# Attention with a channel gate on eight cores: two transposes taken over by DMA, one sum on x put later, and one diagonal block moved from the end into the seventh group

**Profile.** One profiled execution on the slowest core, in us unless ns is written; L12 is line 12 of the kernel. 1 busy time (PEld: TensorE's weight loads), 2 busy tenths in 40 slices (PEclk: granted clock), 3 DMA queues, 4 the chain that ended last, 5 costly groups with the idle time before them and its releaser, 6 DMA issues.

```text
span 413.6 us, 6688 instructions; the slowest of 8 cores (405.4 to 413.6 us)
## 1 busy us (share of the span) xinstructions
PE 390.7 (94%) x2098; PEld 190.8 (46%) x2098; DVE 342.6 (83%) x589; ACT 279.3 (68%) x634; POOL 107.9 (26%) x158
## 2 busy tenths in 40 slices
PE   5988999999999999999999999999999999999790
PEld 0234445444445545455554455444444456555450
DVE  3969976788988989999999999998998954687536
ACT  3996687786877787686877777886568753276100
POOL 2845621221221313131313131342222112121000
PEclk9999999999999999999999999999999999999867
DMA  8995952344353444444444444499769865468505
GB/s 208 249 116 97 151 98 48 56 76 78 59 89 57 79 74 69 86 75 78 72 81 78 77 78 77 83 176 171 137 123 151 149 109 103 78 106 164 164 0 203
DMA packets 59605, 43.70 MB, mean 106 GB/s; under 512 B 44913, under 2 KB 45233, under 8 KB 59570
## 3 DMA queue, kind: packets, MB, share of 16 engines
q0 software_dynamic: 13392, 24.39, 35.2%
q1 hardware_dynamic: 46178, 18.89, 23.0%
HBM read 6.43 MB, written 2.10 MB: 21 GB/s over the span
## 4 chain that ended last, share of the span: by engine, by line
PE 66%; DVE 12%; ACT 9%; issue 7%; DMA 5%; ACTq 0%; SPq 0%; DVEq 0%; POOLq 0%
PE ps L1186 31%; PE ps L1211 24%; PE ps L1228 6%; DVE cacc L955 3%; DMA zsum<-e_ring 3%; DVE weight L975 3%; ACT e_ring L776 2%; DMA store<-xt 2%; DVE t_ring L918 2%; PE ps L1192 2%; ACT keep L661 1%; ACT eh_ring L771 1%; ACT store L732 1%; DVE el_ring L926 1%; DVE store L1114 1%
## 5 line engine op out<-in xcount | busy, mean ns | idle before, releaser
L622 POOL DMA_DIRECT2D zsum<-e_ring x93 | 81.1, 875 | 249.3 <-ACT e_ring L776 245.6
L1186 PE MATMUL ps<-xh 128*128 128x512 f16 (+3 forms) x288 | 104.7, 364 | 2.6 <-ACT store L732 1.5
L732 ACT ACTIVATE store<-ps,nbias 128x512 f32<-128x512 f32 x128 | 86.5, 678 | 30.0 <-DVE weight L975 28.9
L1186 PE MATMUL ps<-xh,xl 128*128 128x512 f16 (+3 forms) x288 | 104.7, 364 | 0.0
L1186 PE MATMUL ps<-xl,xh 128*128 128x512 f16 (+3 forms) x288 | 104.7, 364 | 0.0
L918 DVE SCALAR_TENSOR_TENSOR t_ring<-ps,shift 128x512 f32<-128x512 f32 x104 | 71.4, 687 | 40.0 <-PE ps L1186 30.8
L771 ACT ACTIVATE eh_ring<-t_ring 128x512 f16<-128x512 f32 x104 | 65.4, 629 | 57.0 <-DVE t_ring L918 46.5
L975 DVE SCALAR_TENSOR_TENSOR weight<-store,rz_row,weight 128x512 f32<-128x512 f32 x120 | 89.6, 746 | 1.1
L1211 PE MATMUL ps<-eh_ring,xTh 128*128 128x512 f16 x208 | 80.1, 385 | 0.5 <-DVE el_ring L926 0.4
L1211 PE MATMUL ps<-eh_ring,xTl 128*128 128x512 f16 x208 | 80.3, 386 | 0.0
L1211 PE MATMUL ps<-el_ring,xTh 128*128 128x512 f16 x208 | 80.3, 386 | 0.0
(11 more groups left out here) (126 smaller groups left out, 339.6 us busy)
## 6 DMA issues: line engine op xcount, KB each, us to landing
zsum<-e_ring POOLq DMA_DIRECT2D x93, 256.0 KB, 3.5
store<-xt SPq DMA_DIRECT2D x8, 512.0 KB, 9.6
store<-xq SPq DMA_DIRECT2D x4, 512.0 KB, 8.9
out<-store SPq DMA_DIRECT2D x7, 256.0 KB, 2.1
keep<-keep SPq DMA_TRANSPOSE x24, 3.8
out<-store SPq DMA_DIRECT2D x2, 128.0 KB, 1.9
xh<-xTh SPq DMA_TRANSPOSE x8, 3.4
xl<-xTl SPq DMA_TRANSPOSE x6, 3.8
```

The source lines that it names most:

```text
L622: nc.gpsimd.dma_start(zsum[:, z_copy[v], cols(tile.blk)], e_ring[:, v % E_SLOTS, :], accum_op=ALU.add).then_inc(z_added[v % E_SLOTS], 16)
L732: nc.scalar.activation(store[:, tile.o % EXP_SLOTS, :], ps[:, tile.bank, :], ACT.Exp, bias=nbias[:, n:n + 1], scale=float(2.0 ** (-2 * XS) ...
L1186: last = nc.tensor.matmul(wide(ps[:, slot, new:]), a[:, tile.row, k, :], channels(c, k, tile.blk * TPB + len(kept), TPB - len(kept)), star ...
```

**Starting point.**

| what | value |
|---|---|
| time, median of 3 runs | 412.64 us (412.59 to 413.79) |
| profiled execution's own time | 415.75 us |
| span of the profiled execution, slowest core (core 0) | 413.6 us |
| spans of cores 1 to 7 | 405.8, 411.5, 405.4, 406.3, 408.8, 409.0, 409.3 us |
| mean granted TensorE clock, core 0 / core 3 | 0.980 / 0.990 |
| busy: PE / DVE / ACT / POOL | 390.7 / 342.6 / 279.3 / 107.9 us |
| chain that ended last: PE / DVE / ACT / DMA | 66% / 12% / 9% / 5% |
| accumulating DMAs into `zsum` | 93, 256 KB each, median 3.5 us to landing |

**Computes.**

```python
mu = jnp.mean(x, axis=1, keepdims=True)               # x: (4, 256, 64, 64)
var = jnp.var(x, axis=1, keepdims=True)
x_norm = (x - mu) * jax.lax.rsqrt(var + EPS)
x_flat = x_norm.reshape(B, C, H * W)                  # (4, 256, 4096)
correlation = jnp.einsum('bcn,bcm->bnm', x_flat, x_flat)
attn = jax.nn.softmax(correlation, axis=-1)
context = jnp.einsum('bcm,bnm->bcn', x_flat, attn).reshape(B, C, H, W)
s = jnp.mean(context + x, axis=(2, 3))
h = jax.nn.relu(s @ w1.T + b1)
cw = jax.nn.sigmoid(h @ w2.T + b2)
out = x + gamma * (context * cw[:, :, None, None])
```

**Patch.** The tiles of diagonal block 2 stand in the seventh group (index 6): two of them between the tiles of column block 5 and two between those of column block 2. The own part now ends with the last pair and diagonal block 3. `Z_LATE` is 4, so all four sums of the last block come from the rings, and the end's lists are closer together. The low parts of the first two key blocks are transposed by DMA, and the last of the eight sums on x and its copy stand behind the tile with index 3.

```diff
-LATE = (2, 3)
+SPARE = 2
+SPARE_AT = ((6, 5), (6, 2))
+LAST = 3
...
+            amid = (g, blk) in SPARE_AT
             for t in range(GROUP):
+                if amid:
+                    u = SPARE_AT.index((g, blk)) * GROUP + t
+                    add("direct", SPARE * TPB + u, SPARE, u, True, u == 0, u == TPB - 1)
...
+            if (g, blk) == SPARE_AT[1]:
+                accs.append(SPARE)
...
-        if p == len(pairs) - 1:
-            for t in range(TPB):
-                add("direct", LATE[0] * TPB + t, LATE[0], t, True, t == 0, t == TPB - 1)
-            accs.append(LATE[0])
...
-    OWN0 = TILES - 3 * TPB
+    OWN0 = TILES - 2 * TPB
...
-    Z_LATE = 3
+    Z_LATE = 4
...
-        SUMMED = [0, 0, 9]
-        WHOLE = [0, 2, 9, 11]
-        GATHERED = [4, 6, 11]
-        OWNED = [4, 6, 11]
-        SPREAD = [5, 7, 12]
-        NORMALISED = [5, 7, 12]
+        SUMMED = [0, 0, 5]
+        WHOLE = [0, 2, 5, 6]
+        GATHERED = [3, 6, 8]
+        OWNED = [3, 6, 8]
+        SPREAD = [4, 7, 9]
+        NORMALISED = [4, 7, 9]
...
-                if i < 2:
-                    continue
                 wait_apart(sp, (xTl_done, TPB * (i + 1)))
                 sp.dma_start_transpose(xl[:, n:n + TPB].rearrange("p t k j -> p (t k) j"),
-                                       xTl[:, n:n + TPB, :].rearrange("p t c -> p (t c)")).then_inc(xl_across[i - 2], 16)
+                                       xTl[:, n:n + TPB, :].rearrange("p t c -> p (t c)")).then_inc(xl_across[i], 16)
...
-            def low(i):
-                act.wait_ge(turned_ps, i + 1)
-                for k in range(CH):
-                    nc.scalar.copy(channels(xl, k, prepared[i] * TPB, TPB), wide(ps[:, ACC + k, :])).then_inc(xl_done, 1)
...
-            low(0)
...
-            low(1)
-            row_of_x()
...
+                if tile.k == SUMS_AT + 1:
+                    row_of_x()
...
-            turned_low(0)
-            sums_x(NB - 1).then_inc(xs_ps, 1)
...
-            turned_low(1)
...
+                if k == SUMS_AT:
+                    sums_x(NB - 1).then_inc(xs_ps, 1)
```

More of the change, by code:

```diff
@@ L97, in tile_order @@
                 unit.update({(g * GROUP + t, pair): slot for pair, slot in kept})
-                add("other", QT + g * GROUP + t, blk, t, blk < QB, t == 0, t == GROUP - 1, kept=tuple(kept), taken=taken)
+                add("other", QT + g * GROUP + t, blk, t, blk < QB, t == 0, t == GROUP - 1, kept=tuple(kept), taken=taken,
+                    acc=int(amid))
+            if (g, blk) == SPARE_AT[1]:
+                accs.append(SPARE)
             if blk < QB:
@@ L131, in tile_order @@
     for t in range(TPB):
-        add("direct", LATE[1] * TPB + t, LATE[1], t, True, t == 0, t == TPB - 1)
-    accs.append(LATE[1])
+        add("direct", LAST * TPB + t, LAST, t, True, t == 0, t == TPB - 1)
+    accs.append(LAST)
     return tiles, accs, flips, pairs
@@ L158, in attention_gate_kernel @@
     GROUPS = OTHERS // PER_GROUP
-    OWN0 = TILES - 3 * TPB
+    OWN0 = TILES - 2 * TPB
+    GROUP_AT = [tile.k for tile in others if tile.o % PER_GROUP == 0]
     SIDE0 = OWN0 - TPB
@@ L170, in attention_gate_kernel @@
     turns = [[p for p in range(PAIRS) if pairs[p][0] == i] for i in range(QB)]
-    PAIR_AT = [PAIR0] + [PAIR0 + (p + 1) * TPB for p in range(1, PAIRS)] + [OWN0 + TPB]
-    AFTER = PAIR_AT[1:PAIRS - 1] + [OWN0, OWN0 + 2 * TPB]
-    assert PAIR_AT[PAIRS - 2] == SIDE0 and PAIR_AT[PAIRS - 1] == OWN0 and len(AFTER) == PAIRS
+    PAIR_AT = [PAIR0] + [PAIR0 + (p + 1) * TPB for p in range(1, PAIRS + 1)]
+    assert PAIR_AT[PAIRS - 2] == SIDE0 and PAIR_AT[PAIRS - 1] == OWN0
     ZF = sum(1 for own in turns if own)
@@ L198, in attention_gate_kernel @@
         else:
-            at_step.setdefault(AFTER[tile.pair] + tile.t // 2, []).append(tile)
+            at_step.setdefault(PAIR_AT[tile.pair + 1] + tile.t // 2, []).append(tile)
     for tile in flips:
-        at_step.setdefault(AFTER[tile.pair] + (TPB + tile.t) // 2, []).append(tile)
+        at_step.setdefault(PAIR_AT[tile.pair + 1] + (TPB + tile.t) // 2, []).append(tile)
     assert [c.cx for k in sorted(at_step) for c in at_step[k]] == list(range(len(by_v) + len(flips)))
@@ L238, in attention_gate_kernel @@
         s_early = weight[:, QB * BLK // 2:QB * BLK // 2 + 2 * BLK]
-        s_mem = [keep[:, u * TPB:(u + 1) * TPB, :].rearrange("p s n -> p (s n)") for u in range(2)]
+        s_late = keep[:, TPB:2 * TPB, :].rearrange("p s n -> p (s n)")
+        s_spare = [keep[:, 12:14, :].rearrange("p s n -> p (s n)"), keep[:, 6, :], keep[:, 7, :]]
         fold_f32 = keep[:, 0:2 * BLK // KEEP_COLS, :].rearrange("p s n -> p (s n)").rearrange("p (u n) -> p u n", u=2)
@@ L349, in attention_gate_kernel @@
         row_in = sem("row_in")
-        xl_done = sem("xl_done")
         xh_across = [sem(f"xh_across{i}") for i in range(NB)]
-        xl_across = [sem(f"xl_across{i}") for i in range(2, NB)]
+        xl_across = [sem(f"xl_across{i}") for i in range(NB)]
         dchain = sem("dchain")
         wide_done = sem("wide_done")
-        turned_ps = sem("turned_ps")
         wide_ps = sem("wide_ps")
@@ L420, in attention_gate_kernel @@
         HELD_BACK = [0, 2, 4, 6, 8, 9, 9, 10, 10, 11, 11, 12, 12, 13, 13, 14, 14]
-        SUMMED = [0, 0, 9]
-        WHOLE = [0, 2, 9, 11]
-        GATHERED = [4, 6, 11]
-        OWNED = [4, 6, 11]
-        SPREAD = [5, 7, 12]
-        NORMALISED = [5, 7, 12]
+        SUMMED = [0, 0, 5]
[4 more added lines that the diff above has]
+        NORMALISED = [4, 7, 9]
         CHUNKS = [0, 1, 2, 3, 4, 8]
+        SUMS_AT = 3
         PREPARED_AT = {3: 4, 6: 5, 9: 6, 11: 7}
@@ L484, in copies_by, with mirrored @@
             return copied[tile.k + 1]
[L486 to L492, removed]
+        def mirrored(blk, t):
+            if blk == SPARE:
+                return s_spare[t][:, 0:(TPB - 1 - t) * P]
+            at = t * (TPB - 1) - t * (t - 1) // 2
+            return (s_early if blk in EARLY else s_late)[:, at * P:(at + TPB - 1 - t) * P]
         def cols(blk):
@@ L740, in keep_scores @@
                 act.wait_ge(sub_done, tile.v + 1)
-                if tile.blk == LATE[1] and tile.t == 0:
-                    act.wait_ge(fold_low, FOLDS)
                 if tile.t < TPB - 1:
                     later = slice((tile.t + 1) * P, BLK)
-                    to = mirrored(tile)[:, mirror_at(tile.t) * P:mirror_at(tile.t + 1) * P]
-                    nc.scalar.copy(to, ps[:, tile.bank, later]).then_inc(copy_done, 1)
+                    nc.scalar.copy(mirrored(tile.blk, tile.t), ps[:, tile.bank, later]).then_inc(copy_done, 1)
             def fold_exps(tile):
@@ L1056, in _ @@
                     normalise(prepares(tile))
-                w = tile.o if tile is not None and tile.o is not None else k - PAIR0 + OTHERS
+                w = k - PAIR0 + OTHERS if k >= PAIR0 else -1 if tile.o is None else tile.o
                 if 0 <= w - W_LAG < OTHERS - W_LAG:
@@ L1149, in free_bank @@
                     pe.wait_ge(sub_done, before.v + 1)
[L1151 to L1160, removed]
             def scores(tile):
@@ L1168, in scores @@
                     pe.wait_ge(xh_across[place[tile.blk]], 16)
[L1169 to L1172, removed]
+                    pe.wait_ge(xl_across[place[tile.blk]], 16)
                 slot = tile.bank
@@ L1175, in scores @@
                     kept = [keep[:, unit, tile.t * P:(tile.t + 1) * P] for _, unit in tile.taken]
-                    copies = copied[tile.k - tile.o % PER_GROUP]
+                    copies = copied[GROUP_AT[tile.o // PER_GROUP]]
                 else:
-                    at = [mirror_at(u) + tile.t - u - 1 for u in range(tile.t if tile.pair is None else 0)]
-                    kept = [mirrored(tile)[:, a * P:(a + 1) * P] for a in at]
+                    kept = [mirrored(tile.blk, u)[:, (tile.t - u - 1) * P:(tile.t - u) * P]
+                            for u in range(tile.t if tile.pair is None else 0)]
                     copies = copied[tile.k]
@@ L1310, in _ @@
             with pe.If_ne(search, 0):
-                pe.wait_ge(xl_done, CH * 2)
                 with pe.Fori(0, NB):
```

**Estimate beforehand.** TensorE was taken to set the pace, except ACT at the start and one late DMA at the end; 7 + 1 + 0.5 = 8.5 us on core 0, some 9 to 10 off 412.64, gave 403 us (398.5 to 407).

**Outcome.** New time over old: 0.9877, so faster.

The changed kernel takes 409.29 us (median of 5 runs, 408.27 to 410.20), the kernel before, on the same chip, 413.79 us (5 runs, 412.59 to 415.42). The ratio is 0.9877, with an interval from 0.9837 to 0.9917: 1.2% faster, where 2.3% was forecast (the two medians alone give 0.989). The profiled execution took 408.27 us, with spans from 403.3 to 406.1 us. Before, its spans lay between 405.4 and 413.6 us: the slowest core came down by 7.5 us, the fastest by 2.1 us, and core 3, the fastest before, went from 405.4 to 405.6 us.

What follows compares the result with a forecast made beforehand.

Steps and rivals of the forecast that it cites:

- The end loses some 7 us on core 0: End, core 0: without the late accumulating DMA, 2.75 us of TensorE idling and most of 4.8 us of slow clock go.
- The faster cores win the wait, perhaps 3 us, and all meet near 400 us: End, faster cores, spans from 405.4 us: they keep their clock, win only the wait, perhaps 3 us; cores meet near 400.
- From the measured 412.64 us 9 to 10 us come off: Whole kernel: 8.5 us on core 0 becomes some 9 to 10 us off the measured 412.64 us, as the cores even out.
- The start gives 1 us: Start: ACT loses a 1.07 us pair of copies before the first exponentials and a 0.57 us copy of sums; 1 us.
- Moving block 2 gives between nothing and 1 us: End to seventh group: about 9 us of matmuls move, adding as much there, where DVE and TensorE have little slack; 0 to 1 us.
- the 3.4 us by which the forecast would have gone the other way: Seventh group: added tiles each cost 3.4 us instead of 2.2, the end stays slow, about 416 us; chance of slower 0.03.

**Why the prediction was right in its mechanism and wrong in its size.**

The main cause of the gain is the end of a wait on the slowest cores. One accumulating DMA of block 3's sums, 256 KB, ran beside 2 MB of loads of x and took 8.2 to 10.9 us instead of 3.3. DVE's sum of block 3 waited for it ahead of block 2's reciprocal, and TensorE stood idle until that was there, 2.75 us on core 0, with the clock granted at half for some ten microseconds behind it. Three kernels that each took away one link of this, and changed nothing else, were faster by about as much as each other: with all four last sums from the rings the kernel before took 0.9907 of its time, with the loads held back until that DMA had landed 0.9900, with DVE's sum one step later 0.9897; the whole change took 0.9877. So some three quarters of the gain or more is this wait (0.93 of 1.23%, each uncertain by 0.3 to 0.4 points).

- **The end loses some 7 us on core 0: right.** From the last folded context (the context matmuls of the last "flip" tile) to the last context of block 3 core 0 went from 15.17 to 8.64 us, 6.5 us less. With the ring sums alone it took 7.66 us.
- **The faster cores win the wait, perhaps 3 us, and all meet near 400 us: wrong, and this is the step that failed.** A time of 403 us needs spans near 401 us, as the time lies 2.2 us above the longest span in both profiled executions. Core 3, the fastest, had no wait to win. Its DMA of 8.19 us landed while TensorE still had folded contexts to do, and TensorE was busy 4.92 of 5 us to 390 us. The chain of waits named the DMA on that core too, because a chain shows what came last, not what would be saved. Its stretch went from 7.76 to 8.64 us, 0.9 us longer, since TensorE's sum over block 2 (0.79 us) now stands behind the folded contexts. Before, TensorE idled there not at all on core 3, under 0.5 us on cores 1 and 4, and 1.89 to 2.40 us on cores 5 to 7, whose stretch shrank by 0.9 to 1.4 us. The cores met at 403.3 to 406.1 us.
- **From the measured 412.64 us 9 to 10 us come off: wrong, by the same step and by its starting point.** The forecast added up 8.5 us on core 0 of an execution that had itself taken 415.75 us. Between the two profiled executions the slowest core's span fell by 7.5 us, and 415.75 minus 7.5 is 408.25; the profiled execution of the changed kernel took 408.27, the shortest of its five runs. The median of the runs fell by 3.4 us against the first three runs of the kernel before, 4.5 against all five: those five runs were 0.3 to 3.2 us shorter than the profiled execution, so less could come off them.
- **The start gives 1 us: right, if a little high.** ACT begins its first exponentials 1.4 us earlier by the median (26.17 to 24.76 us), but only 0.7 us is left at the seventh group (210.10 to 209.41 us). The last of the sums on x takes TensorE 1.88 us and now stands ahead of score tiles; that this is what takes half of the gain back was not tested. The place that it and the transposes of low parts left stands empty: ahead of its next matmul TensorE idles 0.39 to 1.89 us on seven of the eight cores, where the kernel before had no idle time.
- **Moving block 2 gives between nothing and 1 us: about right.** The stretch with the seventh group grew by 7.92 us, the own half shrank by 10.10, and the end behind it grew by 0.98 against the kernel with ring sums and the changed start (7.66 to 8.64 us). That is 1.2 us on the trace; in the times it can't be told from nothing (0.9894 without the move, 0.9877 with it). A tile cost the seventh group 2.0 us, not the 3.4 us by which the forecast would have gone the other way. The group had some slack: TensorE idled 1.49 us in it before on core 0 (210.3 to 262.5 us) and 0.55 us after (209.6 to 269.5 us), and on core 2 it is busy all 13 us from 230 to 243 us after. Why it idled there before was not tested.

```profile
230.00:243.00 13.00, 13.00 (x66) 6.39 (x65) 11.53 (x17) 9.17 (x23) 4.35 (x5) 1.00 0.61 105
```

- **Given back at the very end.** On core 3 the time from the last context to the end of the span grew from 11.76 to 12.96 us, and its stores of 256 KB take 3.0 us to landing instead of 2.2; on core 0 it grew from 11.49 to 12.69 us. The prediction had no term for this, and core 0's sum shows its size: 6.5 from the stretch behind the folded contexts, 0.7 from the start and 1.5 from the seventh group and the own half together, less 1.2, is the 7.5 us that came off its span. Neighbouring cores that end together seem to slow each other's stores. Before, counted from each core's first instruction, cores 6 and 7 ended their last contexts 0.5 us apart, the other pairs (0 and 1, 2 and 3, 4 and 5) 2.7 us or more, and only cores 6 and 7 had stores of 2.9 and 3.0 us; after, they ended 2.4 us apart and had 2.2, while the other pairs ended 0.9 to 1.6 us apart and had 3.0 to 3.3. No run was made to test it.

The Trainium skill, page DMA: Bandwidth & Descriptors, section Queues, rings and completion order, says that each DMA engine takes turns between the queues that have work for it, a packet at a time. The kernel with the loads held agrees in kind: beside the loads of SyncE's queue the accumulating DMA of GpSimd's queue took 8.2 to 10.9 us, and apart from them 3.3 us.

**What to carry to other kernels.**

Where a chain names a DMA, look at what the waiting engine has queued behind the wait: here moving DVE's sum one step later, with the DMA as long as ever, won 1%, as much as removing the DMA. The gain from a wait on the slowest core ends at the next core, so read the same stretch on every core before adding terms. And take a sum worked out on a profiled execution from that execution's time, not from the median of other runs.

**What the runs showed of the hardware that was not expected.**

The length of an idle time did not tell whether the clock fell. Core 0 idled 2.75 us and core 2 2.42 us, and both were granted 0.53 to 0.54 of full speed in the stretch from 390 to 395 us, the lower of the two levels for nearly all of it; core 5 idled 2.40 us and kept 1.00; core 6 of the kernel with DVE's sum one step later idled 1.12 us and was granted 0.71. On core 0 the first context behind the idle time, six matmuls, took 2.43 us, on core 3 at the full clock 1.29. The Trainium skill, page TensorE: Matmul & The Clock Gate, section What's actually happening, says that the gate goes by how busy TensorE has lately been. That agrees with these falls, each of which followed an idle time, and the 2.40 us of core 5 beside the 1.12 us of core 6 show that length alone does not decide it.

The new idle time of the changed start can cost the clock as well. In the changed kernel with one sum of block 3 put back on the DMA, core 5 idled 1.89 us there and was then granted half of full speed from 22.98 to 26.40 us; it was the slowest core of that execution, with a span of 407.9 us. Core 2 of the changed kernel idled 1.89 us at the same place and kept 1.00. The old start is not free of it: in the kernel with the ring sums alone core 6, the slowest there too, idled 2.05 us in front of a sum on x and was granted half from 17.31 to 20.72 us.
